# VectorE's order in a step: the softmax row maximum in front of the query's row statistics

### What does this kernel compute?

```python
for _ in range(3):
    prev = slots
    q = _ln(slots, lnq_g, lnq_b) @ wq + bq
    logits = jnp.einsum('bnd,bkd->bnk', k, q) / scale
    attn = jax.nn.softmax(logits, axis=-1) + EPS_ATTN
    attn = attn / jnp.sum(attn, axis=1, keepdims=True)
    upd = jnp.einsum('bnk,bnd->bkd', attn, v)
    slots = upd @ wu + bu + prev
    h = _ln(slots, lnm_g, lnm_b) @ w1 + b1
    slots = jax.nn.gelu(h, approximate=False) @ w2 + b2 + slots
    slots = _ln(slots + x_cls[:, None, :], lnp_g, lnp_b)
```

### What was edited?

In VectorE's step function the block with the row maximum moves up in front of the block with the query's row statistics. No operation is added or taken away.

```diff
                         for j in range(J2):
                             dve.tensor_scalar(PR[:, b % 4, j], PR[:, b % 4, j], rinv[:, b, j:j + 1], EPS_ATTN,
                                               ALU.mult, ALU.add).then_inc(attn_ready, 1)
-                if at_q:
-                    r, half, b = at_q
-                    dve.wait_ge(y_ready, r * (J2 * B) + (J2 * b + J2))
-                    bn_rows(dve, lnq, b, Y[:, b])
                 if it := item(t, s, 1, last):
                     r, half, b = it
                     if half == 0:
                         dve.wait_ge(mid_ready, ring(r, half, b) + (1 + RING))
                         dve.tensor_reduce(nmax[:, b], ps_mid[b % 2][:].rearrange("p (j k) -> p j k", j=J2), AX.X,
                                           ALU.max, negate=True).then_inc(max_ready, 1)
+                if at_q:
+                    r, half, b = at_q
+                    dve.wait_ge(y_ready, r * (J2 * B) + (J2 * b + J2))
+                    bn_rows(dve, lnq, b, Y[:, b])
                 if at_q and not fill:
                     sum_q()
```

### Where does the old version spend its time?

The page is one execution under the profiler, slowest core; times in us unless marked ns, Lnnn a source line. Parts: engine busy times, 40 slices in busy tenths (PEclk is TensorE's granted clock), DMA queues, the critical chain, the costliest instruction groups (busy, mean ns, idle before and its releaser), DMA issues. The chain is left out here.

```text
span 338.7 us, 6940 instructions
## 1 busy us (share of the span) xinstructions
PE 316.1 (93%) x1758; PEld 260.4 (77%) x1758; DVE 294.2 (87%) x851; ACT 235.9 (70%) x563; POOL 202.7 (60%) x385
## 2 busy tenths in 40 slices
PE   8999999999999899799999899799969799999995
PEld 7887888888887778688877788587846577777774
DVE  3699968898899989699999898989898999999874
ACT  2369986968458867386678675656537888888881
POOL 3268965256698763557887636556753965444341
PEclk9999999999999999999999999999998999999999
DMA  7997000000000000000000000000000000000001
GB/s 284 329 344 319 0 1 2 0 0 4 0 2 1 0 3 1 3 1 0 0 1 0 0 0 1 2 0 2 1 0 0 3 31 35 31 29 2 34 31 62
DMA packets 5310, 13.19 MB, mean 39 GB/s; under 512 B 672, under 2 KB 672, under 8 KB 4896
## 3 DMA queue, kind: packets, MB, share of 16 engines
q1 hardware_dynamic: 4160, 10.88, 8.7%
q10 hardware_dynamic: 1120, 1.98, 1.6%
HBM read 10.76 MB, written 2.10 MB: 38 GB/s over the span
## 5 line engine op out<-in xcount | busy, mean ns | idle before, releaser
L293 DVE BATCH_NORM_STATS2 stats<-S 128x6 f32<-128x256 f32 (+1 forms) x112 | 42.1, 417 | 9.4 <-DMA S<-ctx 3.5
L344 PE MATMUL ps_mid<-XT,KT 128*128 128x256 f32 x192 | 46.1, 383 | 3.9 <-ACT XT L360 3.9
L344 PE MATMUL ps_low<-V,PR 128*128 128x257 f32 x192 | 46.4, 384 | 3.5 <-DVE PR L866 3.5
L344 PE MATMUL ps_low<-wn,GT 128*128 128x256 f32 x192 | 46.4, 385 | 1.1 <-ACT GT L642 1.1
L344 PE MATMUL ps_mid<-XT,wt 128*128 128x256 f32 x192 | 45.6, 380 | 0.7 <-ACT XT L360 0.7
L344 PEld LDWEIGHTS ps_low<-V,PR 128*128 128x128 f32 x192 | 35.8, 190 | 10.8 <-DVE PR L866 3.8
L639 ACT ACTIVATE PR<-ps_mid,nmax 128x256 f32<-128x256 f32 x48 | 22.4, 472 | 30.1 <-DVE nmax L876 30.0
L344 PEld LDWEIGHTS ps_low<-wn,GT 128*128 128x128 f32 x192 | 36.8, 194 | 7.1 <-ACT GT L642 2.1
L311 POOL TENSOR_TENSOR lnm_ab<-lnm_mv,mhalf 128x2 f32<-128x2 f32 x24 | 17.3, 721 | 41.5 <-DVE lnm_mv L301 41.5
L344 PEld LDWEIGHTS ps_mid<-XT,KT 128*128 128x128 f32 x192 | 34.6, 190 | 8.9 <-ACT PR L639 4.6
L360 ACT ACTIVATE XT<-ps_t 128x512 f32<-128x512 f32 x56 | 33.2, 592 | 8.6 <-PE ps_t L336 8.6
(11 more groups left out here) (124 smaller groups left out, 704.1 us busy)
## 6 DMA issues: line engine op xcount, KB each, us to landing
S<-ctx SPq DMA_DIRECT2D x8, 256.0 KB, 3.8
X<-x SPq DMA_DIRECT2D x8, 256.0 KB, 3.4
out<-X SPq DMA_DIRECT2D x8, 256.0 KB, 2.0
rowv<-rows SPq DMA_DIRECT2D x1, 1920.0 KB, 9.6
wf<-w_fc_t SPq DMA_DIRECT2D x1, 1024.0 KB, 11.5
wf<-w_proj_t SPq DMA_DIRECT2D x1, 1024.0 KB, 13.5
wt<-w_tr ACTq DMA_DIRECT2D x1, 512.0 KB, 4.3
wn<-w_nat ACTq DMA_DIRECT2D x1, 512.0 KB, 5.4
```

The source lines that it names most:

```text
L293: dve.bn_stats(ln.st[:, at, j, 0:6], tiles[:, j]).then_inc(ln.stats_done, 1)
L344: last = pe.matmul(dst(m), lhs_t[:, c, m * P:(m + 1) * P], rhs[:, c, 0:n], start=(c == 0), stop=(c == 1))
```

### How long did it take before?

| | |
|---|---|
| time, median of 3 runs | 343.67 us (343.62 to 344.61) |
| profiled execution: time / span | 340.61 us / 338.7 us |
| TensorE matmul (PE) busy | 316.1 us, 93% |
| VectorE (DVE) busy | 294.2 us, 87% |
| ScalarE (ACT) busy | 235.9 us, 70% |
| GpSimd (POOL) busy | 202.7 us, 60% |
| granted TensorE clock, mean | 0.995 |

### Did it help?

The kernel needs nearly the same time, 0.38% less.

| | before | after |
|---|---|---|
| time, median of 6 runs each | 343.65 us (343.61 to 344.61) | 342.65 us (342.25 to 342.85) |
| ratio after to before | | 0.9962, 95% interval 0.9949 to 0.9975 |
| profiled execution: time / span | 340.61 / 338.7 us | 342.73 / 340.8 us |
| matmul (PE) / VectorE / ScalarE busy | 316.1 / 294.2 / 235.9 us | 317.5 / 296.0 / 236.0 us |

The kernel is faster by 1.0 us of the medians, by the interval of the ratio 0.9 to 1.75 us. The two profiled spans say the opposite and can't be compared as wholes: in the one of after the granted clock was 0.66 between 266.5 and 271.5 us, where it was 1.00 before, and the kernel after was already 0.86 us later at the centring in front of the first changed steps (114.65 against 113.79 us). So stretches are compared.

What follows compares the result with a forecast made beforehand. TensorE is busiest but held up in the changed steps by a VectorE-ScalarE chain; 0.66 us less the costs leaves about 0.43 us per iteration: 343.67 - 0.86 = 342.81 us, predicted as 342.8 us, range 341.7 to 344.3.

Steps and rivals of the forecast that it cites:

- The filled wait: In s = 18 the maximum moves up by 0.66 us and the statistics fill VectorE's 0.92 us wait for the exponential.
- Only one step of four pays: Per iteration, the first changed step's exponential waits for a table load; the last two have no wait to fill.
- the uncovered distance: From statistics to their sum, no longer covered by the maximum: 0.2 us in the first step, a little in last two.
- The total: A gain of about 0.43 us per iteration, and twice that, 0.86 us, in all.
- That it reaches the end: VectorE runs without a gap to the loop's jump and its first operation behind sets the restart, so the gain lasts.
- The way to the other side: Gain lost to another wait, later coefficients hold ScalarE, eight steps each pay 0.2 us: 345.3 us; chance of slower 0.14.

### Why the prediction came out, and which of its terms did not

The change made the kernel faster by 1.0 us (343.65 to 342.65 us); 342.8 us was forecast. The main cause is the second of the four changed steps (s = 18) in each of the loop's two iterations. There VectorE's row maximum starts earlier, which fills a wait of VectorE, and the query's statistics end later, which holds an addition on GpSimd back until VectorE's softmax scaling is over. With the order changed in that step alone the time was 341.35 us, where the kernel before took 343.73 us (ratio 0.991 to 0.9943); the other three steps give part of it back. What a step is worth is read from a stretch of each iteration: from VectorE's last centring (L328) in front of s = 17 to its softmax reciprocal (L860) of s = 21, the first step behind the changed ones. "The sum" is the operation that adds up a query's row statistics (BATCH_NORM_AGGREGATE).

- **The filled wait: right.** In s = 18 the maximum was to move up by the 0.66 us that the statistics in front of it had held it back, and the statistics were to fill the 0.92 us that VectorE idled until the exponential was done. The idle time went, and the next reciprocal stands 0.65 us earlier with the order changed in this step alone. TensorE's wait of 0.43 us for the copied query went with it.
- **Only one step of four pays: right.** The forecast had gains in s = 18 and costs in the three others. With the order changed in s = 17 alone the stretch grew by 0.35 us, with it changed in s = 19 and 20 alone by 0.37 us. In s = 17 the exponential still started behind ScalarE's table load, which ended 3.15 us behind the centring before and after, so the earlier maximum brought nothing there.
- **What the uncovered distance costs: too small.** The maximum stood between the statistics and their sum and covered the distance between them. The forecast put 0.2 us on losing that in s = 17 and 0.03 us on s = 19 and 20 together (0.66 - 0.2 - 0.43), the latter called "a little" without a working. They cost 0.35 and 0.37 us, three times the forecast's 0.23. The 0.2 us was an estimate from the gap from the statistics' end to their sum where nothing lies between, 0.14 us. But in s = 17 the sum had begun 0.08 us ahead of the end of the maximum, and that is lost as well: it starts 0.23 us later (2.32 instead of 2.09 us behind the centring), the addition behind it another 0.06 us later, and that addition takes 0.69 us instead of 0.65. In s = 19 and 20 a short reciprocal (cinv, 0.15 us) still lies between, but it does not cover the distance: in s = 19 the sum started 0.23 us behind that reciprocal's start instead of 0.08.
- **A gain that was missing: the scaling.** The forecast did not have that VectorE's scaling of the softmax took 1.09 us in s = 19, against 0.62 us in later steps. In the kernel before, GpSimd's addition to Y began 0.06 us behind its start (191.28 against 191.22). GpSimd makes that addition after the query's coefficients, which need the statistics. The statistics now come later, so the addition starts only once the scaling is over (192.39 us, the scaling ends at 192.05). That is 0.47 us an iteration, and it is shown: with the addition cut to 16 of its 256 columns the scaling took 0.62 us in the old order too, and the new order then made the stretch 0.05 us longer instead of 0.43 us shorter. The Trainium skill ("SBUF — State Buffer", "Who interferes with whom") has VectorE's tensor_scalar in a two-port mode and GpSimd share one pair of ports, which the first to issue holds for its whole instruction. The trace agrees: of the two scaling instructions in s = 19 of the kernel before, the one that began ahead of the addition took 0.35 us, the other 0.82 us.
- **The total: right by luck, as two errors cancelled.** A gain of 0.43 us an iteration was forecast and 0.43 us measured (a stretch of 17.97 us became 17.54 us), but as 0.66 - 0.23 in the forecast and as 0.65 + 0.47 - 0.35 - 0.37 = 0.40 us in the runs, which leaves 0.03 us to rounding and small shifts. Had only the costs been sized right, the forecast would have been a loss of 0.06 us an iteration (0.66 - 0.72).
- **That it reaches the end: right as far as the trace shows.** The gain was to last up to the loop's jump, the branch back to the next iteration, and through it. The 0.43 us still stood at the reciprocal of s = 22 (21.56 to 21.13 us behind the centring). Behind the jump 0.31 us of the first iteration's were left, because VectorE's first operation came 2.92 us after its last one instead of 2.81. Over different kernels it was 2.81 to 2.99 us. With the second iteration's 0.43 us the profiles thus show 0.74 us, where 0.86 us was forecast and the medians differ by 1.0 us; where the rest lies isn't settled, as the granted clock differs between executions.

The way to the other side that the forecast named, 0.2 us uncovered in each of the eight steps with the gain lost to another wait and ScalarE held by the later coefficients, did not come. But its cost was real: 0.72 us an iteration against a gain of 1.13 us. ScalarE was held, too: in s = 19 it idled 0.79 us for the query's coefficients, in front of its operation at 192.47 us, and its next exponential began 0.83 us after the maximum was ready (193.47 against 192.64). VectorE and TensorE had other work in that time.

### What carries over to other kernels?

A reorder on an in-order engine is worth one sum per place, not one rule: in this kernel the same swap paid 1.13 us in the step with a wait to fill, 0.65 us of it by the wait, and cost 0.18 to 0.35 us in each of the three without, so it is best made only where the timeline shows the wait. Before two operations change places, ask what the one that moves up was hiding: here it stood between a result and its reader on the same engine. And look for an operation that takes longer in some steps than in others (0.62 against 1.09 and 1.36 us); what runs beside it on another engine may move too when the order changes.

### What did the runs show of the hardware?

- VectorE's two scalings (128x256 f32) take 0.62 us with no addition of GpSimd to Y beside them, and 1.09 or 1.36 us beside GpSimd's additions of the same size; beside additions of 128x16 they took 0.62 us.
- In one execution, of the kernel with the order changed in s = 19 and 20 alone, TensorE idled 2.22 us at the loop's jump instead of 1.78 us, and the granted clock behind it was 0.54 over 3.7 us instead of 1.00, so for most of that time the lower of its two levels, 1.2 GHz. A product of 2.00 us took 3.65 us there, and 0.52 us lost up to VectorE's first operation behind the jump had become 1.68 us by the next iteration's centring. In seven executions of other kernels TensorE idled 1.40 to 1.84 us there, and the same product took 2.00 us. That the longer idling brought the fall isn't shown.
